# A decoder layer on one core: the first combination of each FFN chunk, and its evacuation, at group 28 in place of group 26

## The edit

The two conditions that place the first combination of a chunk are moved from group 26 to group 28: on VectorE that of the copy out of the bank, on TensorE that of the combination itself. On TensorE the combination then stands behind the transposes of group 28, in the chunks that have them (all but the last two).

```diff
@@ VectorE, body(c)
                     if before and n in (23, 24, 25):
                         finish(c - 1, (n - 22) // 2, (n - 22) % 2)
-                    if n == 26:
+                    if n == 28:
                         evacuate_comb(c, 0)
```

## The program it belongs to

```python
h = layernorm(x) @ Wm + bm                      # 4096 tokens x 256
t = h.reshape(4096 * 8, 32)                     # 8 heads of 32
w = softmax(t @ expert_emb)                     # 16 experts
topw, topi = top_k(w, 2)
hmid = gelu(einsum('td,edi->tei', t, W1) + b1)  # every expert: 32 -> 128
eo = einsum('tei,eio->teo', hmid, W2) + b2      # 128 -> 32
comb = (eo[topi] * topw).sum(over the 2 chosen)
x = x + comb.reshape(...) @ Wo + bo
```

## Baseline

| | |
|---|---|
| time, median of 3 runs (lowest to highest) | 1669.93 us (1666.84 to 1672.39) |
| the profiled execution: time / span | 1664.64 us / 1662.9 us |
| TensorE matmuls busy | 1525.0 us (92%) |
| ScalarE busy | 1124.8 us (68%) |
| VectorE busy | 1037.1 us (62%) |
| GpSimd busy | 723.3 us (43%) |
| GELU, 512 instructions | 483.4 us busy, 1039 ns each |
| idle of ScalarE just before a GELU, whole kernel | 64.0 us, of which 63.6 us until an up-projection |

### Profiler output for the unedited kernel

One profiled execution on the slowest core, in us unless ns is written; L12 is line 12 of the kernel. 1 busy time (PEld: TensorE's weight loads), 2 busy tenths in 40 slices (PEclk: granted clock), 3 DMA queues, 4 the chain that ended last, 5 costly groups with the idle time before them and its releaser, 6 DMA issues. The chain is left out here.

```text
span 1662.9 us, 43929 instructions
## 1 busy us (share of the span) xinstructions
PE 1525.0 (92%) x16550; PEld 852.1 (51%) x16550; DVE 1037.1 (62%) x1545; ACT 1124.8 (68%) x1626; POOL 723.3 (43%) x658
## 2 busy tenths in 40 slices
PE   3899999983999999999999995789999989999998
PEld 2566666641555556665555662344444444444443
DVE  6777777754666666666666667174655646473734
ACT  2566666663655565555555652688989989898986
POOL 3333333311455555555555554234444434443543
PEclk8999999997999999999999997899999999999999
DMA  7211111101423322333233331655646565665662
GB/s 220 80 40 38 38 39 38 39 21 51 86 59 74 68 57 57 60 73 66 59 73 67 77 66 44 161 116 127 153 121 160 125 144 129 142 139 129 152 152 80
DMA packets 161595, 150.67 MB, mean 91 GB/s; under 512 B 26147, under 2 KB 126515, under 8 KB 161462
## 3 DMA queue, kind: packets, MB, share of 16 engines
q1 hardware_dynamic: 155814, 142.58, 37.4%
q10 hardware_dynamic: 5648, 6.23, 1.2%
HBM read 87.70 MB, written 10.50 MB: 59 GB/s over the span
## 5 line engine op out<-in xcount | busy, mean ns | idle before, releaser
L2106 ACT ACTIVATE p_act_out<-p_ps_u 128x1024 f32<-128x1024 f32 x512 | 483.4, 1039 | 64.0 <-PE p_ps_u L2207 63.6
L2009 DVE SCALAR_TENSOR_TENSOR p_pr<-p_ps_e,p_b2c,p_gb 128x512 f32<-128x512 f32 x256 | 192.1, 750 | 286.4 <-PE p_ps_e L2222 284.3
L2207 PE MATMUL p_ps_u<-p_hx,w 99*32 99x512 f16 x4096 | 321.2, 387 | 27.7 <-ACT p_act_out L2106 21.6
L2222 PE MATMUL p_ps_e<-p_act_out,p_w 128*32 128x256 f32 x4096 | 317.7, 383 | 10.4 <-DMA p_fold<-in_fold_in_dram 6.4
L1890 POOL TENSOR_TENSOR p_half<-p_pr 128x1024 f32<-128x1024 f32 x63 | 158.0, 2508 | 349.8 <-DVE p_pr L2009 324.7
L1244 POOL TENSOR_TENSOR p_half_sum<-p_prob 128x512 f32<-128x512 f32 x128 | 163.9, 1280 | 155.0 <-ACT p_prob L1342 154.6
L1071 DVE TENSOR_REDUCE p_nm<-p_ps_s 128x2 bf16<-128x1024 f32 x128 | 156.4, 1222 | 80.2 <-PE p_ps_s L1527 80.2
L365 DVE TENSOR_REDUCE p_nm<-p_ps_s 128x4 bf16<-128x1024 f32 x128 | 157.4, 1230 | 62.2 <-PE p_ps_s L657 62.1
L2222 PEld LDWEIGHTS p_ps_e<-p_act_out,p_w 128*32 128x32 f32 x4096 | 128.8, 111 | 117.0 <-issue 9.8
L2207 PEld LDWEIGHTS p_ps_u<-p_hx,w 99*32 99x32 f16 x4096 | 80.8, 96 | 185.1 <-ACT p_act_out L2106 103.8
L1342 ACT ACTIVATE p_prob<-p_ps_t 128x1024 f32<-128x1024 f32 x128 | 130.6, 1020 | 53.0 <-PE p_ps_t L1553 52.6
(11 more groups left out here) (241 smaller groups left out, 2568.9 us busy)
## 6 DMA issues: line engine op xcount, KB each, us to landing
p_gb<-gates_t SPq DMA_DIRECT2D x256, 256.0 KB, 5.4
p_ks<-p_kp SPq DMA_DIRECT2D x192, 128.0 KB, 2.4
p_qs<-p_qp SPq DMA_DIRECT2D x192, 64.0 KB, 2.1
p_qs<-p_parts SPq DMA_DIRECT2D x192, 32.0 KB, 2.0
p_hx<-h_parts SPq DMA_DIRECT2D x192, 32.0 KB, 5.4
p_ks<-p_parts SPq DMA_DIRECT2D x186, 32.0 KB, 2.0
C<-in_ctx_dram ACTq DMA_DIRECT2D x4, 1024.0 KB, 11.7
out_dram<-p_y SPq DMA_DIRECT2D x16, 256.0 KB, 6.4
```

What stands on the lines that cost most here:

```text
L2009: nc.vector.scalar_tensor_tensor(pr[:, h % 2, g, :], ps_e[n % 2][:], b2c[:, g:g + 1], gb[:, (HF * c + h) % 3, g, :], ALU.add, ALU.mult).th ...
L2106: nc.scalar.activation(act_out[:, i % 16:i % 16 + 2, :], ps_u[i // 2 % 2][:], ACT.Gelu, scale=1.0 / (H_SCALE * W_SCALE)).then_inc(gelu_don ...
L2207: ins = pe.matmul(ps_u[i // 2 % 2][rows, i % 2, :], w1[:, e, rows], hx[:, h, :], start=True, stop=True, skip_group_check=True)
L2222: ins = pe.matmul(ps_e[n % 2][HD * j:HD * (j + 1), cols], w2[:, 4 * g + j, :], act_out[:, (4 * n + j) % 16, cols], start=True, stop=True, ...
```

## A guess before measuring

In the FFN ScalarE's GELUs and TensorE run nearly at one pace, so TensorE's holds idle ScalarE. Gains of 2.5 and 1.4 us less 0.2 us make 3.7 us, 1669.9 to 1666.2 us; range 1662.0 to 1670.5 us.

## Timing with the edit

The edit saved 0.59% of the run time.

| | before | changed |
|---|---|---|
| median of 20 runs (lowest to highest) | 1671.07 us (1665.38 to 1676.29) | 1660.47 us (1654.33 to 1672.29) |
| the profiled execution: time / span | 1664.64 us / 1662.9 us | 1661.94 us / 1660.1 us |

The ratio is 0.9941, with a 95% interval from 0.9928 to 0.9955: 9.9 us faster, between 7.5 and 12.0 us. The two profiled executions differ by only 2.7 us; each is one run out of a spread of 11 to 18 us, so the traces are read group by group and not by their spans.

The account below looks back on a forecast made before the run.

Parts of the forecast that it names:

- The cause: Behind group 26 TensorE waits for VectorE to empty the bank, 4.9 us in 7 chunks; the change removes that.
- the most that the wait can give, 4.9 us: TensorE's wait at group 26, 0.7 us in 7 chunks, caps the gain at just under 0.3%.
- The price of the new place: Behind group 28's transposes nearly the combination's whole 1.07 us shows as new idle time of ScalarE.
- Sum of the terms: Groups 26 and 28: chunks 1 to 5 gain 2.5 us, 6 and 7 gain 1.4, chunk 0 loses 0.2; 3.7 gained.
- The way to the other side: At group 28 1.16 plus 1.07 us idle against 1.56: 5.4 us lost, 1675.3 us; slower by over 0.3% had chance 0.07.

Follow-up runs that it names:

- the second comparison: The unmodified changed kernel timed once more beside the experiments, against 28 runs of the kernel before (median 1668.69 us): 1660.38 us, ratio 0.9958.

## Afterwards

### Why the prediction was wrong

The forecast was 1666.2 us, 3.7 us gained, in a range from 1662.0 to 1670.5 us; measured were 1660.5 us, 9.9 us gained.

- **The cause was right.** The forecast was that the change removes TensorE's wait for VectorE to empty the one bank that both combination and output projection use, and nothing else of weight. The main cause of the measured gain is that wait: with it removed and the combination left behind group 26 the kernel took 1662.0 us, ratio 0.9958 to before, as much as the changed kernel timed beside it (1660.4 us, 0.9958); with the combination behind group 28 and the wait put back it took 1669.3 us, ratio 1.0005. The place by itself gains nothing: a chunk without irregular stops takes 74.91 us with the combination behind group 26 and no wait, 75.00 us behind group 28 and no wait, and 75.83 and 75.79 us with the wait.
- **What failed is the step "the most that the wait can give, 4.9 us".** It took the listed idle time, 0.7 us in 7 chunks, for the price of the wait. With the wait alone removed, ScalarE's idle time after the combination fell from 1.56 to 0.65 us and group 26 by 0.90 us, 6.2 us in seven chunks. The row of the combination's weight load before had shown more than 0.71 us: TensorE's weight loads stood idle 1.16 us ahead of it, while the matmul's row named VectorE for 0.71 us. With the wait gone the gap ahead of the weights was nil at group 26 and 0.17 us behind the transposes, so nearly the whole 1.16 us hung on the wait.
- **The price of the new place was put too high.** The forecast took the 1.07 us for which the combination's matmuls are busy as new idle time behind the transposes. It was 0.84 us, close to the 0.88 us for which TensorE's stream is held, from the combination's weights to the next up-projection; group 28 grew by 0.87 us.
- **Sum of the terms.** Per chunk 1 to 5 the forecast was 0.5 us and the traces show 0.80 (1.67 less 0.87); for chunks 6 and 7 0.7 us against 0.90 and 0.86; chunk 0 loses 0.54 us and not 0.2, since group 27 grew by 0.44 us as well. That makes 5.2 us for 3.7. In a pair of kernels in which most gate loads were left out, and with them TensorE's irregular stops (pauses in its stream of matmuls that no semaphore explains), the FFN differs by 5.9 us. These sizes alone do not take the time out of the forecast's range: 1669.9 less 5.2 is 1664.7 us.
- **The way to the other side did not happen.** It held that most of the 1.16 us ahead of the combination's weights was not VectorE's doing and would return at group 28. It returned as 0.17 us.
- **What stays open.** The first comparison gives 7.5 to 12.0 us and the second 4.0 to 10.0 us; 5.2 to 5.9 us lie inside the second alone, and the two weighted together give 8.8 us, between 7.0 and 10.7 (an estimate that takes them as independent). So some 1 to 5 us beyond the terms are real, and they are what took the time out of the range; their cause is not shown. The granted clock hardly is it: in the second comparison its mean was 0.9724 in the runs of before and 0.9728 in those of the changed kernel, and within one kernel a run was about 1.2 us shorter for each 0.001 more. The irregular stops are a candidate, but they are in both kernels. A stop at group 30 of chunk 3 stands in both traces of before and in neither of the changed kernel, whose chunk 3 is 2.6 to 4.1 us shorter; it is gone as well from the kernel with the wait put back, which gained nothing. Chunk 6 of the changed kernel has stops that lengthen a group by 1.48 and 0.93 us. From the first GELU to the end the four traces of whole kernels average 627.3 and 622.1 us, 5.2 us apart; behind chunk 0 they are 6.6 us apart. Both traces of before are of executions below the medians of their sets, by 6.4 and 2.4 us, so what its usual executions spend more is in no trace.

### What to carry to other kernels

Where one engine paces another through two buffers, move the asking instruction behind the point where its operand is surely free, or move the freeing one ahead; the two were worth the same here, 0.9958 each. Price such a wait by what the paced engine stands idle with and without it, not by the idle time listed beside the one instruction: here 0.71 us was listed and 0.90 us came back. A block moved behind other work costs the time until the next instruction of its engine starts, 0.88 us here, not the busy time of its own matmuls, 1.06 us.

### What the runs showed of the hardware that was not expected

TensorE stopped in its stream of matmuls with no wait between them, for 0.3 to 2.2 us, in one to three places of the FFN behind chunk 0 in each of the six traces with all gate loads, eleven times in all. With 12 of 256 gate loads left (HBM reads down from 87.70 to 23.74 MB) both traces had none, and the FFN of the kernel before took 623.24 us for 626.90 and 627.78. That the loads bring the stops about is shown. The page of the kernel before lists an instruction queue (packets, MB, share of 16 engines' span), whose packets are of about 16 KB:

```profile
q8 instruction: 94, 1.54, 0.4%
```

The traces tie the stops to it. In the FFN TensorE runs 255 weight loads and matmuls on average from one of these packets to the next, which fits their being its own instructions; the packets come about 8.5 us apart, and each of the eleven stops ends 1.25 to 1.65 us after one of them has landed. The stops are thus, as far as times can show it, waits for instructions that came late; the other 361 of 372 packets behind chunk 0 brought no such stop. By which way the gate loads delay the packets is not shown. The Trainium skill's page "Runtime: NRT & Kernel Launch" (Instruction fetch mechanics) says that a sequencer fetches its instructions in 16 KiB blocks over a DMA queue of its own and calls the cost mostly hidden; the packet size agrees with the trace, and so does "mostly", with 11 of 372.

The start of the first GELU, ahead of which all kernels are the same, lay between 1035.77 and 1040.58 us in the eight traces. That alone is nearly as much as the change is worth in any of them, so single spans could not have carried a verdict. The granted clock goes with it: ahead of the first GELU TensorE was at the lower of its two levels, 1.2 GHz, for 63 to 64 us in the three traces that started it at 1035.8 to 1036.7 us, for 70 us in the three at 1036.7 to 1037.2 us, and for 77 and 78 us in the two at 1039.6 and 1040.6 us.
